# Attention after batch normalisation: the reciprocals of four tiles' row sums in one instruction

## What was changed

VectorE takes the reciprocals of a group in one instruction of 128 x 4, after the transpose of the group's fourth tile, in place of one of 128 x 1 after each tile's transpose. `inv_ready` then counts groups, and TensorE waits for `group + 1` in place of `(group + 1) * GROUP`. The columns of a group lie side by side in `row_sum` and in `inv_sum`.

```diff
@@ turn_blocks
                 nc.vector.transpose(turned[:, buf, :, :, t, :].rearrange("p q m i -> p m q i"),
                                     probs[:, j % PROBS, :].rearrange("p (m q j) -> p m q j", m=TILES, q=BLOCKS),
                                     ).then_inc(turned_ready, 1)
-                nc.vector.reciprocal(inv_sum[:, j % INVERSES:j % INVERSES + 1],
-                                     row_sum[:, j % SMALL:j % SMALL + 1]).then_inc(inv_ready, 1)
+                if t == GROUP - 1:
+                    first, sums = (j - t) % INVERSES, (j - t) % SMALL
+                    nc.vector.reciprocal(inv_sum[:, first:first + GROUP], row_sum[:, sums:sums + GROUP]).then_inc(inv_ready, 1)
@@ spread_inverses
-                pe.wait_ge(inv_ready, (group + 1) * GROUP)
+                pe.wait_ge(inv_ready, group + 1)
```

## The program it belongs to

```python
B, C, H, W = x.shape                                   # 32, 128, 32, 32
t = (x - mean) * jax.lax.rsqrt(var + EPS)              # statistics over batch and positions
t = t * gamma[None, :, None, None] + beta[None, :, None, None]
t = t.reshape(B, C, H * W).transpose(0, 2, 1)
q, k, v = jnp.split(t @ W_kqv.T + b_kqv, 3, axis=-1)
s = jnp.einsum('bnc,bmc->bnm', q, k) / scale
attn = jax.nn.softmax(s, axis=-1)
o = jnp.einsum('bnm,bmc->bnc', attn, v) @ W_proj.T + b_proj
return o.transpose(0, 2, 1).reshape(B, C, H, W) + x
```

## Where the time went without the edit

| what | value |
|---|---|
| median of 3 runs | 922.13 us (922.13 to 922.38) |
| the profiled execution: its time, its span | 924.84 us, 923.0 us |
| TensorE matmuls (PE), busy | 851.3 us, 92% |
| TensorE weight loads (PEld), busy | 700.1 us, 76% |
| VectorE (DVE), busy | 822.1 us, 89% |
| ScalarE (ACT), busy | 721.1 us, 78% |
| GpSimd (POOL), busy | 688.5 us, 75% |
| chain of waits that ended last | PE 88%, DVE 4%, DMA 3%, issue 2%, ACT 1% |
| reciprocals at L480 | 256, 31.0 us busy, 121 ns each, first start 63.1 us, last 899.1 us |
| transposes of the reciprocals at L599 | first start 89.9 us, last 910.7 us |
| the same matmul group of two neighbouring images | starts at 419.87 and 446.18 us, 26.31 us for eight tiles |
| mean granted TensorE clock | 0.997 of full speed |

### Profiler output for the unedited kernel

How to read it: one execution, slowest core, us unless ns; L and a number is a source line. 1 busy time by engine, 2 the same in 40 slices (tenths; PEclk the granted TensorE clock), 3 DMA queues, 4 the chain that set the end, 5 groups by cost and what they waited for, 6 DMA issues and landing times.

```text
span 923.0 us, 15032 instructions
## 1 busy us (share of the span) xinstructions
PE 851.3 (92%) x4045; PEld 700.1 (76%) x4045; DVE 822.1 (89%) x1100; ACT 721.1 (78%) x1069; POOL 688.5 (75%) x325
## 2 busy tenths in 40 slices
PE   1057999999999999999999999999999999998996
PEld 1045888888888888888888888888888888886875
DVE  6979899999999999999999999999999999997991
ACT  1058888888888888888888889888888898886772
POOL 0015888878777888787778887877788878776776
PEclk9999999999999999999999999999999999999999
DMA  9927777877777778877777788777777887777585
GB/s 340 410 80 175 160 199 199 225 200 186 199 188 199 199 199 222 203 188 197 191 196 198 199 219 208 183 202 194 192 198 199 216 210 191 193 197 187 137 206 137
DMA packets 64254, 185.05 MB, mean 200 GB/s; under 512 B 18672, under 2 KB 19184, under 8 KB 64240
## 3 DMA queue, kind: packets, MB, share of 16 engines
q1 hardware_dynamic: 62976, 184.62, 77.6%
q10 hardware_dynamic: 1264, 0.27, 0.1%
HBM read 33.82 MB, written 16.78 MB: 55 GB/s over the span
## 4 chain that ended last, share of the span: by engine, by line
PE 88%; DVE 4%; DMA 3%; issue 2%; ACT 1%; SPq 1%; DVEq 0%
PE value_sums L621 38%; PE scores L587 13%; PE scores L588 12%; PE scores L589 12%; PE projected L572 6%; PE inv_bank L599 3%; PE projected L565 2%; PE projected L566 2%; PE projected L567 2%; DVE stats L424 1%; DMA x_in<-in_x 1%; DMA turned<-in_x 1%; DVE neg_max L466 1%; DVE turned L477 1%; SPq L197 1%
## 5 line engine op out<-in xcount | busy, mean ns | idle before, releaser
L269 POOL TENSOR_TENSOR pt_low<-pt_raw,pt_high 128x1024 fp32r<-128x1024 f32 x256 | 612.9, 2407 | 162.3 <-ACT pt_high L364 119.3
L379 ACT ACTIVATE probs<-scores,neg_max 128x1024 f32<-128x1024 f32 x256 | 286.1, 1118 | 137.2 <-DVE neg_max L466 135.1
L466 DVE TENSOR_REDUCE neg_max<-scores 128x1 f32<-128x1024 f32 x256 | 310.9, 1214 | 54.8 <-PE scores L589 53.0
L477 DVE STREAM_TRANSPOSE turned<-probs 128x1024 f32<-128x1024 f32 x256 | 315.6, 1233 | 0.2 <-DMA pt_raw<-turned 0.2
L364 ACT CAST pt_high<-pt_raw 128x1024 fp32r<-128x1024 f32 x256 | 266.6, 1042 | 6.6 <-DMA pt_raw<-turned 6.6
L587 PE MATMUL scores<-u_high,y_high 128*128 128x512 f32 x512 | 207.6, 406 | 6.2 <-ACT probs L379 5.0
L588 PE MATMUL scores<-u_low,y_high 128*128 128x512 f32 x512 | 200.8, 392 | 0.0
L589 PE MATMUL scores<-u_high,y_low 128*128 128x512 f32 x512 | 200.3, 391 | 0.0
L621 PE MATMUL value_sums<-pt_high,v_high 128*128 128x512 f32 x512 | 143.9, 403 | 8.4 <-issue 3.4
L621 PE MATMUL value_sums<-pt_high,v_low 128*128 128x512 f32 x512 | 136.7, 390 | 0.0
L621 PE MATMUL value_sums<-pt_low,v_high 128*128 128x512 f32 x512 | 136.5, 389 | 0.0
(11 more groups left out here) (64 smaller groups left out, 641.2 us busy)
## 6 DMA issues: line engine op xcount, KB each, us to landing
pt_raw<-turned SPq DMA_DIRECT2D x1024, 128.0 KB, 2.4
turned<-in_x SPq DMA_DIRECT2D x32, 512.0 KB, 8.8
x_in<-in_x SPq DMA_DIRECT2D x32, 512.0 KB, 3.9
out_dram<-x_in SPq DMA_DIRECT2D x32, 512.0 KB, 2.9
w_in<-in_w_kqv ACTq DMA_DIRECT2D x1, 192.0 KB, 4.3
wp_in<-in_w_proj ACTq DMA_DIRECT2D x1, 64.0 KB, 5.2
col_in<-in_b_kqv ACTq DMA_DIRECT2D x2, 0.5 KB, 10.4
col_in<-in_gamma ACTq DMA_DIRECT2D x1, 0.5 KB, 7.4
```

The source lines that it names most:

```text
L269: nc.gpsimd.tensor_tensor(slab(pt_low[:, buf, a]), pt_raw[:, a, :], slab(pt_high[:, buf, a]).bitcast(F32), ALU.subtract).then_inc(pt_low_r ...
L379: nc.scalar.activation(probs[:, j % PROBS, :], scores[j % 2][:, :], ACT.Exp, bias=neg_max[:, s:s + 1], scale=1.0, accum_out=row_sum[:, s:s ...
L466: nc.vector.tensor_reduce(neg_max[:, j % SMALL:j % SMALL + 1], scores[j % 2][:, :], axis=AX.X, op=ALU.max, negate=True).then_inc(max_ready, 1)
L477: nc.vector.transpose(turned[:, buf, :, :, t, :].rearrange("p q m i -> p m q i"), probs[:, j % PROBS, :].rearrange("p (m q j) -> p m q j", ...
```

## Timing with the edit

New time over old: 1.0041, so close to no change.

The changed kernel took 925.99 us (median of 6 runs, 924.49 to 926.86), the kernel before 922.25 us beside it (6 runs, 920.41 to 922.83). The ratio is 1.0041, with a 95% interval of 1.0028 to 1.0055: slower by 3.7 us. Of the profiled executions, the changed kernel's took 926.18 us with a span of 924.4 us; that of before took 924.84 us, which is 2.6 us above its own median.

A forecast was written before the change was run, and what follows sets the result against it. The prediction took TensorE to bound the kernel, with only the filling stage able to gain: at most 0.24 us plus perhaps 0.1 us, so 0.1 to 0.3 us off 922.13 us. Forecast 921.9 us, between 920.7 and 922.9 us.

The forecast's parts named there:

- TensorE bounds the kernel; VectorE has room: From 400 to 800 us: TensorE's matmuls busy 399.49 of 400 us, VectorE with about 31 us to spare.
- the prediction had about 8 us: VectorE's queue: 192 reciprocals removed, each freeing 0.04 us, about 8 us in all.
- In the steady stage that only lengthens VectorE's waits: Steady stage: the freed VectorE time, about 8 us, only lengthens its waits for scores and adds no wait on TensorE.
- TensorE's instructions stay as they are in number and shape: TensorE's stream: the change leaves its instructions the same in number and shape; no time given.
- The first ninety microseconds give back 0.1 to 0.3 us: Filling stage up to 90 us: shorter waits for exponentials, at most 0.24 us, and perhaps 0.1 us for low parts.
- the 3.4 us stall in TensorE's issue: Loop's end: one TensorE issue stall of 3.4 us; its vanishing would give about 918.7 us.
- Its strongest way to be slower: TensorE's issue: a second 3.4 us stall from VectorE's shifted timing or shorter code, about 925.5 us; slower outcome's chance 0.04.

The follow-up runs named there:

- the filling reciprocals: Changed kernel plus a one-column reciprocal, into columns nobody reads, after the transposes of each group's first three tiles: 921.60 us, ratio 0.9959 against the kernel before.
- the second trace of the kernel before: Kernel before, unchanged, run again for another trace: 922.90 us, ratio 0.9995; its profiled execution took 923.28 us.

## Afterwards

### Why the prediction was wrong

The prediction was 921.9 us (920.7 to 922.9) and no difference that counts; the change made the kernel slower by 0.41% (1.0028 to 1.0055), 925.99 against 922.25 us.

**The main cause.** With the changed kernel, the code that TensorE needs when it leaves its loop over the middle pairs is fetched too late. The 16 KB block starts 7.6 to 8.0 us behind TensorE's last branch in all three traces of it, TensorE stands still for 4.0 to 4.3 us, and the granted clock falls to half for 3.4 us (0.63 us for a matmul, not 0.39 us), so that three tiles at the exit take 13.3 to 13.6 us, where 7.75 to 8.1 us are enough when the block is fetched 1.2 to 1.7 us behind the branch. Giving VectorE's 192 instructions back, as reciprocals that nobody reads, brought the changed kernel from 926.63 to 921.60 us on one chip and, in its trace, the fetch to 1.2 us behind the branch; writing TensorE's loop out, so that there is no exit, brought it from 926.40 to 918.71 us on another (by the traces, 5.6 us at the exit and 1.5 us in the loop). The kernel before has the late fetch in only some executions: in two of its three traces, and its median moved from 922.25 to 924.97 and 925.89 us from chip to chip. There the changed kernel, at 926.40 and 926.63 us, was no longer clearly slower (ratios 1.0009 and 1.0012, both intervals across 1). The granted clock says the same of the executions without a trace: it was 0.996 or lower in 28 of 29 of the changed kernel, in none of 12 with the reciprocals given back, and in 33 of 104 of the kernel before. So the change does not make TensorE's work slower; it makes a stall that was occasional the rule.

**The sum.** Against the changed kernel with the filling reciprocals, the trace of the changed kernel is 1.9 us ahead at tile 240 (840.72 against 842.60 us), loses 5.5 us over the next three tiles (13.60 against 8.07 us), is 3.7 us behind at the row maximum of the last tile (893.35 against 889.64 us) and 4.7 us behind at the end of the span. Against the second trace of the kernel before, which had the early fetch, it is 0.9 us ahead at tile 240, 5.0 us behind at the last tile and 2.9 us at the end. These two differences, 4.7 and 2.9 us, lie on either side of the measured 3.7 us. They explain it only if the timed runs of before in the first comparison mostly had the early fetch. Of those, neither a trace nor a granted clock is on record, so this is argued and not shown; at 920.41 to 922.83 us they lie where kernels with the early fetch lie.

**The tail.** Both differences hold what the clock did near the end, behind 905 us: where it falls there, eight matmuls take 3.67 in place of 2.11 us. Such a fall is in all three traces of the changed kernel and in two of the three of before, so it is not the change's alone, but the change may make it more frequent. With TensorE's loop written out, the granted clock was 0.997 in four of five timed runs with the change, whose trace has this fall, and 0.999 or 1.000 in ten of twelve without it. No run separated it.

**"TensorE bounds the kernel; VectorE has room."** Held. TensorE is busy for 399.48 of 400 us in the middle, and VectorE's busy time fell from 822.1 to 812.4 us, where the prediction had about 8 us.

**"In the steady stage that only lengthens VectorE's waits."** The waits did lengthen, those for scores from 53.0 to 62.0 us, but the step missed a gain. A pair of images took 52.64 us before and 52.52 to 52.56 us in the changed kernel, about 1.5 us over the loop, at the same number of matmuls. With the two halves of the change separated, the gain goes with VectorE's instructions: 52.52 us with the four-column reciprocal and the old wait, 52.63 us with the old reciprocals and the new wait, 52.65 us with the filling ones. How a short instruction of VectorE slows matmuls that wait for nothing was not tried; in the trace of before, neighbouring matmuls start 0.230 us apart where a reciprocal falls between them and 0.228 us elsewhere, while the gain asks for 0.01 us per missing reciprocal.

**"TensorE's instructions stay as they are in number and shape."** Wrong: the loop's body has four register instructions more, since the old threshold shared its value with another wait. Alone they cost nothing that shows (ratio 1.0005, 0.9987 to 1.0023, with the signal once per group and the old reciprocals). On another chip a kernel with them, and with as many instructions on VectorE as before, was even 4.2 us faster than the kernel before (921.60 against 925.82 us); what brought that was not separated. The stall came four instructions earlier, which fits them. With the four-column reciprocal and the old wait the kernel took 924.77 us (1.0019, 1.0002 to 1.0036), so VectorE's side alone brings a loss; the two together seem to fix the late fetch, where VectorE's side alone leaves it frequent. The second half of this is read from runs on different chips, and is argued, not shown.

**"The first ninety microseconds give back 0.1 to 0.3 us."** Too small to tell: at the row maximum of tile 16 the changed kernel was 0.4 us behind, and kernels with either kind of reciprocal are spread over more than 1 us there.

**The step that failed.** The prediction took the 3.4 us stall in TensorE's issue as a fixed cost of the loop's end, the same on both sides, so that its sum has no term for it: 922.13 us less 0.1 to 0.3 us. In place of that nothing, the exit took 13.3 to 13.6 us in the changed kernel against 7.75 us with an early fetch, a loss of over 5 us, of which the faster loop gave 1 to 2 us back. It had a warning at hand: the profiled execution took 924.84 us against a median of 922.13 us, so the trace showed an execution with something in it that the timed ones mostly lacked, and the largest single oddity in it was this stall. Its strongest way to be slower, a second such stall through VectorE's shifted timing, at about 925.5 us and with a chance of 0.04, had the trigger and nearly the time. Its mechanism was another: the runs show no second stall, but the same one, longer and in nearly every execution.

**Code fetches.** Where TensorE's code is written out, the trace has blocks of 16,384 bytes, about 26 us apart. The Trainium skill, page "Runtime: NRT & Kernel Launch", section "Instruction fetch mechanics", says that an engine's code is refilled in 16 KiB blocks of 256 instructions by the sequencer's own queue while the current block runs, and that a taken branch to code outside the window of two pages forces a fetch and a stall.

### What to carry to other kernels

Where one engine is saturated, a relief of another is worth little, and a few microseconds at the exit of the saturated engine's loop can outweigh it: look for an idle time "issue" behind the loop, and check whether every execution has it before taking it as a constant. If the profiled execution's time differs from the median by more than the change is expected to bring, take a second trace first. When a semaphore's threshold changes in a loop, look at what register arithmetic it shared.

### What the runs showed of the hardware

- A loop of TensorE whose pass takes 52.6 us, about as long as two blocks of 16 KB of code last when it is written out, ran for 13 passes without any code fetch on its queue. In the first trace of the kernel before, the fetch ahead was at 105.5 us, in the first of 14 passes, and the next at 842.5 us, 7.5 us behind the last.
- Leaving it cost nothing or an idle time of 3.0 to 4.3 us until the missing code was there. In five traces, with idle times of 3.4 to 4.3 us, the clock fell to 1.2 in place of 2.4 GHz for 3.4 us, which costs up to half of that again; in one trace of the kernel before, with 3.0 us, the clock stayed up.
- Written-out TensorE code, fetched block by block, gave 52.51 us per pair against 52.64 us with the loop, and 52.45 against 52.52 to 52.56 us in the changed kernel.
- A reciprocal of 128 x 1 took 121 ns and held VectorE's queue for 0.04 us; one of 128 x 4 took 135 ns and 0.06 us.
